# Second attention: other DRAM layout of queries and keys, normalisation and value bias on other engines

### What does this kernel compute?

```python
x = x + _layernorm(_L0_attn_ref(_layernorm(x), ...))
x = x + _layernorm(_L0_ffn_ref(_layernorm(x), ...))
x = x + _layernorm(_L1_attn_ref(_layernorm(x), ...))   # here
x = x + _layernorm(_L1_ffn_ref(_layernorm(x), ...))    # 24 experts, top 2

def _L1_attn_ref(x, Wq, bq, Wk, bk, Wv, bv, Wo, bo):   # x: 4 x 1024 x 128
    q, k, v = proj(Wq, bq), proj(Wk, bk), proj(Wv, bv) # 16 heads of 8
    q = _apply_rope(q, cos, sin) * 8 ** -0.5
    k = _apply_rope(k, cos, sin)
    attn = softmax(einsum('bhsd,bhtd->bhst', q, k))
    out = einsum('bhst,bhtd->bhsd', attn, v)
    return out.reshape(B, S, 128) @ Wo.T + bo
```

### Which lines change?

Queries are stored in DRAM as six groups, keys as their three parts once, shifts (with two rows of zeros) in a tensor of their own; nothing else is padded. The groups of keys are made at load time by three loads for each half of the partitions. Rows of ones are loaded into the key buffers once. The score products take 51 rows in place of 64. Each chunk is stored by itself. ScalarE applies `x * r1 + nmr` and copies the values out of PSUM; TensorE adds the value bias with a product of one row. The first batch's first keys and the ones are loaded from ScalarE's queue, and TensorE's wait for `w_in` moves from ahead of the first half to its end.

```diff
+def load_queries(queue, S, Q, b, c, ts, sem):
+    for a in range(2):
+        src = S["q"][b, a, :, :, ts].rearrange("g (r n h) t -> (g r) n h t", n=NQ, h=2)[:, c, :, :]
+        queue.dma_start(Q[64 * a:64 * a + ROW_SHIFT, :, :], src).then_inc(sem, 16)
+def load_keys(queue, S, K, b, c, sem):
+    for a in range(2):
+        for g, count in RUNS:
+            src = S["k"][b, a, 0:count, :, :].rearrange("s (r n h) t -> (s r) n h t", n=NQ, h=2)[:, c, :, :]
+            queue.dma_start(K[64 * a + 8 * g:64 * a + 8 * (g + count), :, :], src).then_inc(sem, 16)
+def load_shifts(queue, S, Q, b, c, ts, sem):
+    for a in range(2):
+        queue.dma_start(Q[64 * a + ROW_SHIFT:64 * a + ROWS_QK, :, :], S["sh"][b, :, 8 * a + 2 * c:8 * a + 2 * c + 2, ts]
+                        ).then_inc(sem, 16)
...
             for b in range(B):
-                for a in range(2):
-                    r0 = 64 * a + ROW_SHIFT
-                    for w in range(2):
-                        sp.dma_start(S["qk"[w]][b, r0:r0 + 16].rearrange("r n h t -> r n (h t)"),
-                                     pad[16 * w:16 * w + 16, :].unsqueeze(1).broadcast_to([16, NQ, 2 * L])
-                                     ).then_inc(pad_out, 16)
+                for s in range(1, 3):
+                    sp.dma_start(S["sh"][b, s], pad[:]).then_inc(sh_out, 16)
...
+                for a in range(2):
+                    rows = slice(64 * a, 64 * a + 64)
+                    if w == 0:
+                        for run, (g, count) in enumerate(RUNS):
+                            sp.dma_start(S["q"][b, a, g:g + count, :, ts].rearrange("g p t -> p g t"),
+                                         parts[rows, slot(i), run:run + 1, ts].broadcast_to([64, count, CH])
+                                         ).then_inc(part_out[slot(i)], 16)
+                    else:
+                        sp.dma_start(S["k"][b, a, :, :, ts].rearrange("s p t -> p s t"), parts[rows, slot(i), :, ts]
                                      ).then_inc(part_out[slot(i)], 16)
...
-            for b in range(B - 1):
-                stack(4 * b + 2, 0, L)
-                stack(4 * b + 3, 0, L)
-                if b >= 1:
-                    shift_row(b - 1)
-            stack(4 * B - 3, 0, CH)
-            stack(4 * B - 2, 0, L)
-            shift_row(B - 2)
-            stack(4 * B - 1, CH, CH)
+            for i in range(2 * NCH):
+                parts_row(i)
+                if i % 4 == 3 and i >= 7:
+                    shift_row(i // 4 - 1)
             shift_row(B - 1)
...
+            def normed(b):                                   # ScalarE
+                act.wait_ge(nmr_done, b + 1)
+                for t in range(b * TB, (b + 1) * TB):
+                    z = nc.scalar.activation(Z[:, t, :], X[:, t, :], ACT.Identity, bias=nmr[:, t:t + 1],
+                                             scale=r1[:, t:t + 1])
+                z.then_inc(z_done, 1)
+            def value(k):
+                act.wait_ge(v_mm, k + 1)
+                nc.scalar.copy(R["V"][...], pV[:]...).then_inc(v_read, 1)
...
                         for j in range(4):                   # TensorE
+                            mm(pV[:, j * P:(j + 1) * P], R["ones"][0:1, :], bv[0:1, :], start=True, stop=False)
                             last = mm(pV[:, j * P:(j + 1) * P], ZT[:, (4 * k + j) * P:(4 * k + j + 1) * P], wv[:],
-                                      start=True, stop=True)
+                                      start=False, stop=True)
...
             def load(k, c):                                  # second_scores, SyncE
-                sp.dma_start(Q[c % 2][:], S["q"][b, :, c, :, half * CH:(half + 1) * CH]).then_inc(qk_in[c % 2], 16)
-                sp.dma_start(K[c % 2][:], S["k"][b, :, c, :, :]).then_inc(qk_in[c % 2], 16)
+                load_queries(sp, S, Q[c % 2], b, c, ts, qk_in[c % 2])
+                load_shifts(sp, S, Q[c % 2], b, c, ts, qk_in[c % 2])
+                if k or c:
+                    load_keys(sp, S, K[c % 2], b, c, qk_in[c % 2])
...
         def _(act):
+            load_keys(act, S, K[0], 0, 0, qk_in[0])
+            for i in range(2):
+                for a in range(2):
+                    act.dma_start(K[i][64 * a + ROW_SHIFT:64 * a + ROWS_QK, :, :],
+                                  A["ones_row"].rearrange("s (h t) -> s h t", h=2)).then_inc(ones_in, 16)
...
-            pe.wait_ge(w_in, 48)                             # now in half(), if first and g == G - 1
```

More of the change, by code:

```diff
@@ L662 @@
 ROW_SHIFT = 8 * len(SPLIT_Q)
+ROWS_QK = ROW_SHIFT + 3
+def load_queries(queue, S, Q, b, c, ts, sem):
[11 more added lines that the diff above has]
+                        ).then_inc(sem, 16)
+DMAS_Q = 2
+DMAS_K = 2 * len(RUNS)
 UNITS = B * NQ
@@ L689, in second_projections @@
         ok = sb("b_ok", [HEADS, 2])
-        pad = sb("b_pad", [32, 2 * L], BF16)
+        pad = sb("b_pad", [HEADS, L], BF16)
         st = sb("b_st", [P, T, 6])
-        mean, v128, r1, t1, t2 = (sb(f"b_s{i}", [P, T]) for i in range(5))
+        mean, v128, r1, t1, t2, nmr = (sb(f"b_s{i}", [P, T]) for i in range(6))
         pT = [pb("b_pt0"), pb("b_pt1")]
@@ L697, in second_projections @@
         (w_in, var_done, std_done, z_done, zt_mm, zt_done, ab_mm, ab_read, q_done, hi_done, r_done, mid_done,
-         lo_done, sq_done, n_mm, n_read, v_mm, v_read, m2_done, sh_done, m_done, pad_done, pad_out, pad_in, sh_out,
+         lo_done, sq_done, n_mm, n_read, v_mm, v_read, m2_done, sh_done, m_done, pad_done, sh_out,
          ok_done, ok_mm) = (sem("b_" + n) for n in (
@@ L701, in second_projections @@
              "r_done", "mid_done", "lo_done", "sq_done", "n_mm", "n_read", "v_mm", "v_read", "m2_done", "sh_done",
-             "m_done", "pad_done", "pad_out", "pad_in", "sh_out", "ok_done", "ok_mm"))
+             "m_done", "pad_done", "sh_out", "ok_done", "ok_mm"))
         part_out = [sem(f"b_part_out{i}") for i in range(4)]
-        vs = sem("b_vec")
+        vs, nmr_done = sem("b_vec"), sem("b_nmr_done")
         slot = lambda i: 2 * (i // 4 % 2) + i % 2
@@ L713, in _ @@
             sp.dma_start(bv[:], A["bv1"].partition_broadcast(P)).then_inc(w_in, 16)
-            sp.wait_ge(pad_in, 16)
+            sp.wait_ge(pad_done, 1)
             for b in range(B):
-                for a in range(2):
-                    r0 = 64 * a + ROW_SHIFT
-                    for w in range(2):
-                        sp.dma_start(S["qk"[w]][b, r0:r0 + 16].rearrange("r n h t -> r n (h t)"),
-                                     pad[16 * w:16 * w + 16, :].unsqueeze(1).broadcast_to([16, NQ, 2 * L])
-                                     ).then_inc(pad_out, 16)
@@ L723, in stack, with parts_row @@
-            def stack(i, t0, nt):
-                b, w = i // 4, i % 2
+                for s in range(1, 3):
+                    sp.dma_start(S["sh"][b, s], pad[:]).then_inc(sh_out, 16)
+            def parts_row(i):
+                b, w, ts = i // 4, i % 2, slice(i // 2 % 2 * CH, (i // 2 % 2 + 1) * CH)
                 sp.wait_ge(lo_done, i + 1)
                 sp.wait_ge(mid_done, i + 1)
[L727 to L735, removed]
+                for a in range(2):
[7 more added lines that the diff above has]
+                        sp.dma_start(S["k"][b, a, :, :, ts].rearrange("s p t -> p s t"), parts[rows, slot(i), :, ts]
@@ L736, in stack @@
                                      ).then_inc(part_out[slot(i)], 16)
             def shift_row(b):
-                if b == 0:
-                    sp.wait_ge(pad_out, 64 * B)
                 sp.wait_ge(sh_done, b + 1)
-                for a in range(2):
-                    sp.dma_start(S["q"][b, 64 * a + ROW_SHIFT, :, :, :].rearrange("n h t -> (n h) t"),
-                                 sh[8 * a:8 * a + 8, b, :]).then_inc(sh_out, 16)
-            for b in range(B - 1):
-                stack(4 * b + 2, 0, L)
-                stack(4 * b + 3, 0, L)
-                if b >= 1:
-                    shift_row(b - 1)
@@ L751, in _ @@
-            stack(4 * B - 3, 0, CH)
-            stack(4 * B - 2, 0, L)
-            shift_row(B - 2)
-            stack(4 * B - 1, CH, CH)
+                sp.dma_start(S["sh"][b, 0], sh[:, b, :]).then_inc(sh_out, 16)
+            for i in range(2 * NCH):
+                parts_row(i)
+                if i % 4 == 3 and i >= 7:
+                    shift_row(i // 4 - 1)
             shift_row(B - 1)
-            sp.wait_ge(sh_out, B * 2 * 16)
+            sp.wait_ge(sh_out, B * 3 * 16)
             for i in range(4):
-                sp.wait_ge(part_out[i], (B // 2 + i // 3) * 6 * 16)
+                sp.wait_ge(part_out[i], B // 2 * 2 * 16 * (6, 2)[i % 2])
@@ L770, in zt @@
                 nc.scalar.copy(ZT[:, k * CH:(k + 1) * CH], pT[k % 2][:]).then_inc(zt_done, 1)
+            def normed(b):
[6 more added lines that the diff above has]
+                act.wait_ge(v_mm, k + 1)
```

(50 more changed lines are left out.)

### What does the profiler show before the change?

One profiled execution on the slowest core, in us unless ns is written; L12 is line 12 of the kernel. 1 busy time (PEld: TensorE's weight loads), 2 busy tenths in 40 slices (PEclk: granted clock), 3 DMA queues, 4 the chain that ended last, 5 costly groups with the idle time before them and its releaser, 6 DMA issues. The chain is left out here.

```text
span 1230.2 us, 18943 instructions
## 1 busy us (share of the span) xinstructions
PE 937.5 (76%) x6570; PEld 437.2 (36%) x6570; DVE 597.7 (49%) x2007; ACT 789.4 (64%) x1186; POOL 362.4 (29%) x333
## 2 busy tenths in 40 slices
PE   4736974760799999999999999988598578777650
PEld 4634752330122222222222223323375336345650
DVE  7488667893002444434445162424351325485557
ACT  1133341552799999999999999874663545565630
POOL 6222442552200000000000000315674653654743
PEclk8677986885899999999999999999799779798885
DMA  3000006556911212121211121356864634566741
GB/s 96 1 1 1 1 1 138 149 149 180 333 52 52 69 52 68 51 68 51 68 44 61 44 68 52 89 140 209 180 140 140 188 101 139 164 184 138 157 112 51
DMA packets 90016, 122.58 MB, mean 100 GB/s; under 512 B 9486, under 2 KB 54287, under 8 KB 89810
## 3 DMA queue, kind: packets, MB, share of 16 engines
q1 hardware_dynamic: 76048, 92.92, 24.9%
q0 software_dynamic: 12448, 27.81, 10.7%
q10 hardware_dynamic: 1442, 0.86, 0.2%
HBM read 74.76 MB, written 46.79 MB: 99 GB/s over the span
## 5 line engine op out<-in xcount | busy, mean ns | idle before, releaser
L1472 ACT ACTIVATE s_e<-s_ps 128x1024 f32<-128x1024 f32 x512 | 486.7, 1025 | 31.0 <-PE s_ps L1621 30.3
L1634 PE MATMUL s_acc<-s_e,s_v 128*32 128x512 f32 x2048 | 273.6, 606 | 0.1
L1621 PE MATMUL s_ps<-s_q,s_k 64*128 64x512 bf16 x1024 | 195.8, 388 | 52.0 <-ACT s_e L1472 22.7
L1106 POOL DMA_INDIRECT x_in<-x_tokens,rows_of x72 | 71.0, 986 | 504.5 <-DVE rows_of L1265 455.1
L1621 PEld LDWEIGHTS s_ps<-s_q,s_k 64*128 64x128 bf16 x1024 | 49.2, 93 | 322.3 <-ACT s_e L1472 274.6
L2065 ACT ACTIVATE e_ht<-e_pn,ln_hid 128x288 f32<-128x288 f32 x192 | 85.6, 506 | 57.8 <-PE e_pn L1961 33.3
L1947 PE MATMUL e_ph<-w,e_xt 128*32 128x512 f32 x576 | 94.9, 682 | 27.9 <-ACT e_hs L2032 18.7
L1977 PE MATMUL e_py<-w,e_ht 128*96 128x128 f32 x768 | 107.1, 289 | 0.0
L1977 PEld LDWEIGHTS e_py<-w,e_ht 128*96 128x96 f32 x768 | 96.4, 176 | 0.0
L1106 POOL DMA_INDIRECT e_ya<-y_rows,take x64 | 65.0, 1016 | 36.0 <-issue 32.2
L1961 PE MATMUL e_pn<-ident,e_hs 128*128 128x128 f32 x216 | 40.7, 307 | 42.5 <-DVE e_hs L2121 19.7
(11 more groups left out here) (423 smaller groups left out, 1445.6 us busy)
## 6 DMA issues: line engine op xcount, KB each, us to landing
s_k<-stack_k SPq DMA_DIRECT2D x32, 512.0 KB, 4.4
h_rows<-e_hs SPq DMA_DIRECT2D x54, 256.0 KB
s_q<-stack_q SPq DMA_DIRECT2D x32, 256.0 KB, 3.3
w<-in_w SPq DMA_DIRECT2D x1, 6144.0 KB, 21.9
h_rows<-x_res SPq DMA_DIRECT2D x18, 256.0 KB
y_rows<-e_ys SPq DMA_DIRECT2D x24, 192.0 KB
stack_q<-b_parts SPq DMA_DIRECT2D x8, 384.0 KB, 4.2
stack_k<-b_parts SPq DMA_DIRECT2D x6, 384.0 KB, 4.4
```

Of the source, the lines that this page charges most:

```text
L1106: nc.gpsimd.indirect_dma_start(dst, None, rows, bass.IndirectOffsetOnAxis(ap=idx, axis=0), compute_op=op).then_inc(R["landed"][k % FLIGHT] ...
L1472: nc.scalar.activation(E[g % 4][:, 2 * pair:2 * pair + 2, :], pS[pair][:].rearrange("p (a s) -> p a s", a=2), ACT.Exp, scale=SCALE).then_i ...
L1621: last = nc.tensor.matmul(pS[pair][:, a * CH:(a + 1) * CH], K[c % 2][rows, pair, j * P:(j + 1) * P], Q[c % 2][rows, pair, :], start=True, ...
L1634: last = nc.tensor.matmul(acc[hu % 2][32 * h:32 * h + 32, :], V4[c % 2][:, j, h, :], E[g % 4][:, h, :], start=j == 0, stop=j == TB - 1)
```

### What were the times without the change?

| what | before |
|---|---|
| time, median of 3 (lowest to highest) | 1231.31 us (1228.76 to 1232.24) |
| the profiled execution's own time | 1231.97 us |
| its span in the profile | 1230.2 us |
| busy over the span: TensorE / ScalarE / VectorE / GpSimd | 937.5 / 789.4 / 597.7 / 362.4 us |
| DMA traffic | 122.58 MB in 90016 packets |
| projections stage | about 191 to 304 us |
| scores stage | from 304 us on |

### What happened to the run time?

Run time went up by 1.3%.

The changed kernel took 1248.91 us (median of 10 runs, 1236.22 to 1255.54) against 1230.39 us for the kernel before (10 runs of the same comparison, 1225.59 to 1235.61). The medians are 18.5 us apart. The ratio of the mean times is 1.0133 with a 95% interval of 1.0096 to 1.0170, so it is slower by 1.3%. The profiled execution after has a span of 1249.8 us; its own time, 1251.63 us, is not among the ten.

A forecast was written before the change was run, and what follows sets the result against it. VectorE was taken to pace the projections (82.0 of 101 us busy) and ScalarE's exponentials to bind the scores; gains of 7 + 8 + 2 = 17 us took 1231 to 1214 us, range 1204 to 1224.

The forecast's parts named there:

- the handover: Between projections and scores: the last shift's store goes out at about 291.5 instead of 299.03, 8 us off the path.
- The step that failed: In the projections: TensorE gains 32 small bias products, about 9 us by estimate, and has room for them.
- The term of 7 us: In the projections: half of the 15.8 us of normalising and value copies taken off VectorE counts as gain, 7 us.
- the moved wait: Before the first score product: the wait behind three weight loads moves away, key and ones loads replace it; 2 us gain.
- The strongest way to the other side: ScalarE's eight-tile runs delay rounding, small loads stall 32 score units by 0.6 us or more; 1238 us; slower: chance 0.04.
- The fear about ScalarE's order: In the projections: ScalarE's eight-tile normalising runs hold up the rounding chain; no separate size given.

### Why was the prediction wrong?

**The main cause.** The 32 one-row products that add the value bias made TensorE the pacing engine of the projections. The projections grew from 100.3 to 122.7 us; with only these products left out of the changed kernel they took 103.3 us, and the kernel 1224.3 us in place of 1248.9. Two things make up those 19.4 us. The products themselves cost 9.8 us when the value copy stays on VectorE, measured twice: the kernel before with them took 110.1 us for its projections against 100.3, and the changed kernel with the copy on VectorE 116.7 with and 106.9 without them. The other 9.6 us come only when the copy out of PSUM stands on ScalarE as well. In the kernels' medians the products cost 8.3 and 5.2 us in these two pairs and 24.6 us in the changed kernel; what the handover gives back and the scatter of the experts are in these numbers too.

**The step that failed: TensorE gains about 9 us from the bias products, and has room for them.** The size was too small by a factor of two to three, and the room was the wrong thing to look at. The prediction took the busy time of the value products (8.8 us) for that of as many bias products. They took 17.7 us and lengthened the value products between them from 8.8 to 18.5 us: a group for one chunk of 512 tokens took 1.05 us before and 3.4 us after, with starts 0.42 us apart, at the same granted clock of 1.00. That is about 19 us of TensorE over eight chunks (an estimate, 8 x 2.35 us from these two groups); with the stretches of lower clock it was 27.4 us (17.7 + 18.5 - 8.8). Only one row takes part in a bias product, and it still took as long as a value product over 128 rows (360 against 376 ns). The Trainium skill, "TensorE: Matmul & The Clock Gate", in its table "Why this matters for your kernels", says that a single product over 32 rows takes the same time as one over 128; the trace agrees, and shows it for one row. And 57 of 101 us busy did not mean 44 us of room: the value products stand in TensorE's order between the products for a query chunk and those for a key chunk, so what is added to them moves the key chunk's products, and with them its rotation on VectorE. VectorE's wait for TensorE rose from 9.9 to 44.5 us.

**What doubled it: the copy on ScalarE; how is only in part shown.** TensorE may not start the next chunk's first value or bias product before ScalarE has emptied the value bank, the part of PSUM that holds the value products. The changed kernel's timeline of ScalarE shows what stands ahead of that copy:

```profile
245.09 0.56 ACT L805 COPY b_n<-b_pn 16x512 f32<-16x512 f32 x1
247.49 1.06 ACT L800 ACTIVATE b_m<-b_m 16x1024 f32<-16x1024 f32 x1 [1.84 <-DVE b_m L907]
248.45 0.56 ACT L795 COPY v_all<-b_pv 128x512 f32<-128x512 f32 x1
```

and TensorE's:

```profile
244.64 1.02 PE L969 MATMUL b_pb<-b_zt,b_wab 128*128 128x512 f32 x2
249.06 0.48 PE L974 MATMUL b_pv<-b_bv,ones 1*128 1x128 f32 x2 [3.41 <-ACT v_all L795]
...
251.04 0.79 PE L974 MATMUL b_pv<-b_bv,ones 1*128 1x128 f32 x2
```

The values were ready long before; the copy stood behind a square root (L800) that waited 1.84 us for VectorE, which had in turn waited for TensorE. Such waits come to 8.9 us in the changed kernel and to none with the copy on VectorE, where the projections are 6.0 us shorter with the products in place. So much is shown: where the copy stands makes the difference, in the kernel's time as well (1236.3 us against 1248.9; the ratios to before, 1.0043 and 1.0133, have intervals that do not meet). With the normalising alone put back on VectorE the waits for the copy stayed (9.2 us), and the projections took 118.8 us.

But the wait by itself is not the 6.0 us. Here are the windows from the stage's first statistics to the flag that ends it, first for the changed kernel, then with the copy on VectorE. After the stretch and its length come the busy time (and instructions) of TensorE, of its weight loads, of VectorE, ScalarE and GpSimd, then the granted TensorE clock, the DMA share and GB/s.

```profile
190.15:313.00 122.85, 89.42 (x242) 43.86 (x242) 69.14 (x131) 60.57 (x120) 44.96 (x33) 0.72 0.36 92
192.32:309.10 116.78, 83.34 (x242) 41.24 (x242) 67.97 (x139) 56.77 (x112) 40.99 (x33) 0.78 0.38 97
```

TensorE was not busy for 33.4 us in both (122.85 - 89.42 and 116.78 - 83.34): what it no longer waited for the copy it waited elsewhere. The whole difference is in the busy time of the same 242 products, 89.4 against 83.3 us, at a granted clock of 0.72 against 0.78 of full speed. (Over 191 to 292 us it was 0.75 in the changed kernel and 0.79 before.) In the changed kernel's timeline above, products took 0.48 us right after the wait of 3.41 us and 0.79 us from 251.04 on, and the clock granted in 249.9 to 254.0 us was 0.54. Whether the long waits brought the lower clock, or the two executions differed in it for another reason, was not tried; products slowed to 0.80 us at 237.11 too, with only a wait of 0.52 us ahead of their group. The kernels' medians differ by 12.7 us, twice what the projections show, and the rest stays open.

The other 3.6 us of the doubling are what the copy on ScalarE wins without the products (103.3 against 106.9), and no longer wins with them. TensorE waited for the copy then too, but only 4.6 us.

**The term of 7 us, half of what comes off VectorE, was wrong too.** It came to nothing. With the products out of the way, normalising and copies on ScalarE gave projections of 103.3 us, and with both on VectorE, under the same layout, 102.2 us. VectorE was 82 of 101 us busy, but the time it no longer worked it waited: 18.5 us for TensorE and 15.1 us for ScalarE's rounding in the run without products, where it had been 9.9 and 4.3 us. Four new operations of VectorE, which compute the mean times the scale for ScalarE, also took 3.2 us that the forecast left out. With only the normalising moved, the projections were even 4.7 us longer (106.9). My reading is that a stage in which every chunk goes TensorE, VectorE, GpSimd, ScalarE, VectorE, ScalarE, GpSimd with two buffers is bound by that round, not by the busiest engine in it; no run with more buffers tried this. ScalarE's normalising took 12.7 us in all, as forecast (12.5), and its copies 4.5 us (forecast: 5).

**The handover: right.** The store of the last shift (the row that the exponential subtracts) was to leave at once instead of behind the long stores, for 8 us. From the flag to the first score product the time fell from 21.5 to 13.4 us, 8.1 us, and it was 13.4 to 13.8 us in every kernel with the new layout. With the layout and the moved wait alone the kernel took 1225.2 us, ratio 0.995 to the kernel before.

**The moved wait: 2 us predicted, none measured.** TensorE was no longer to wait for three weight loads ahead of the first score product. From the first load to the first score product it is 9.2 us both times. The weight loads no longer hold TensorE; by the profile the four loads of ones, the last of ten on ScalarE's queue, do, and they are in no earlier. The new layout and the moved wait were not run apart.

**The strongest way to the other side named the wrong place.** It feared that ten small loads in place of two would stall each unit of the scores by 0.6 us or more, and that ScalarE's runs of eight normalising operations would hold up the chain. From the first score to the last exponential it took 510.1 us before and 511.6 us after, so the scores hide them. The fear about ScalarE's order was half right: the projections took 4.7 us more with the normalising alone on ScalarE (106.9 against 102.2), but the larger loss came from the products, which the prediction had called affordable, and from its value copy together with them.

### What carries over to other kernels?

Before work is moved to an engine with idle time, look where in its order it will stand and who waits for what comes behind it: 43% idle time on TensorE was no room, since the new products stood between two results that VectorE was waiting for. A bias added by a one-row product cost a whole product here, and with the slowing of the value products each one lengthened its group by 0.59 us (2.35 us over four), more than the time of two value products alone; where another engine must read the result out of PSUM anyway, the addition there (0.68 us for a chunk) was far cheaper than 2.35 us of TensorE. And when several parts change at once, price them in pairs: the products alone cost the projections 9.8 us, the copy alone won 3.6 us, and the two together cost 15.8 us (122.7 against 106.9) where the sum is 6.2.

### What did the runs show of the hardware?

With one-row and 128-row float32 products alternating into one PSUM bank, the 128-row ones went from 282 ns to 376 ns on average, part of which is a lower clock. At a granted clock of 1.00 four of them with four one-row ones took 3.4 us in place of 1.05 us, more than three times for twice the count. Which part of the alternation does this, the change of shape, the two products that add into the same columns, or another, was not tried, for instance with all bias products ahead of all value products; it stays open.
